# Six front stages of a hybrid network: two sequences in lockstep in a pass of their own, biases added by GpSimd

**Profile.** One profiled execution on the slowest core, in us unless ns is written; L12 is line 12 of the kernel. 1 busy time (PEld: TensorE's weight loads), 2 busy tenths in 40 slices (PEclk: granted clock), 3 DMA queues, 4 the chain that ended last, 5 costly groups with the idle time before them and its releaser, 6 DMA issues.

```text
span 5005.3 us, 56648 instructions
## 1 busy us (share of the span) xinstructions
PE 3808.3 (76%) x20278; PEld 1942.8 (39%) x20278; DVE 2255.9 (45%) x6009; ACT 1689.3 (34%) x3865; POOL 945.2 (19%) x1409
## 2 busy tenths in 40 slices
PE   4778767787678877788767777677876787777877
PEld 2334244343433434334344333433344333343333
DVE  3354433545336353364433544336443455333553
ACT  1224422244122541224412344123531235313353
POOL 0132201322013210132101321014210141101411
PEclk8778877788777797777877889678886788867888
DMA  2001200012000110002100021000110001100011
GB/s 91 1 1 30 43 26 1 0 32 41 26 1 0 38 35 26 1 0 42 31 26 1 2 41 33 24 1 5 37 33 24 1 6 37 35 22 1 6 37 33
DMA packets 80401, 108.89 MB, mean 22 GB/s; under 512 B 16865, under 2 KB 74209, under 8 KB 78690
## 3 DMA queue, kind: packets, MB, share of 16 engines
q1 hardware_dynamic: 80098, 104.98, 9.2%
HBM read 31.57 MB, written 2.10 MB: 7 GB/s over the span
## 4 chain that ended last, share of the span: by engine, by line
PE 45%; DVE 15%; issue 12%; SPq 10%; ACT 9%; DMA 4%; POOL 4%; POOLq 0%; DVEq 0%
SPq L338 10%; DVE arena L883 3%; PE banks L1344 3%; PE banks L1409 3%; PE banks L1365 3%; PE banks L1164 3%; PE banks L1323 2%; PE banks L1381 2%; PE banks L1324 2%; DMA arena<-mixed_scores 2%; PE banks L1158 2%; ACT arena L559 2%; DMA mixed_scores<-arena 2%; PE banks L1213 1%; PE banks L1073 1%
## 5 line engine op out<-in xcount | busy, mean ns | idle before, releaser
L627 ACT ACTIVATE e_hidden<-e_hidden 128x448 f32<-128x448 f32 (+15 forms) x512 | 334.5, 656 | 646.7 <-DVE e_hidden L973 646.6
L1381 PE MATMUL banks<-e_hidden,weights_e 128*64 128x32 f32 (+15 forms) x2048 | 402.4, 479 | 45.6 <-ACT e_hidden L627 45.6
L973 DVE TENSOR_TENSOR e_hidden<-banks,e_hidden_table 128x448 f32<-128x448 f32 (+15 forms) x512 | 366.8, 721 | 155.9 <-PE banks L1365 155.7
L391 POOL TENSOR_TENSOR rstd<-var_plus_eps,constants 128x4 f32<-128x4 f32 x80 | 81.1, 1014 | 1616.9 <-DVE var_plus_eps L749 1616.9
L457 POOL TENSOR_TENSOR arena<-arena,weights_e 128x160 f32<-128x160 f32 (+7 forms) x256 | 198.8, 778 | 826.6 <-PE banks L1365 826.4
L1365 PE MATMUL banks<-arena,weights_e 32*64 32x192 f32 (+7 forms) x2048 | 231.8, 532 | 133.0 <-DMA arena<-mixed_scores 120.4
L1073 PE MATMUL banks<-weights_a,x_normed 128*128 128x128 f32 x256 | 78.8, 460 | 284.5 <-DVE x_normed L753 284.5
L1013 DVE TENSOR_TENSOR x<-banks,x 128x128 f32<-128x128 f32 x32 | 9.3, 292 | 601.0 <-PE banks L1416 601.0
L500 ACT ACTIVATE x_normed_feature<-banks 128x256 f32<-128x256 f32 x144 | 53.0, 379 | 630.7 <-PE banks L1073 623.7
L457 POOL TENSOR_TENSOR mixed_scores<-mixed_scores,weights_e 128x32 f32<-128x32 f32 (+7 forms) x256 | 140.5, 552 | 577.5 <-PE banks L1365 577.5
L1381 PEld LDWEIGHTS banks<-e_hidden,weights_e 128*64 128x64 f32 x2048 | 118.8, 159 | 319.8 <-ACT e_hidden L627 185.3
(11 more groups left out here) (282 smaller groups left out, 7556.6 us busy)
## 6 DMA issues: line engine op xcount, KB each, us to landing
mixed_scores<-w_proj_dram SPq DMA_DIRECT2D x8, 2560.0 KB, 9.9
arena<-mixed_scores SPq DMA_DIRECT2D x32, 256.0 KB
arena<-mixed_scores SPq DMA_DIRECT2D x32, 240.0 KB
arena<-mixed_scores SPq DMA_DIRECT2D x32, 224.0 KB
arena<-mixed_scores SPq DMA_DIRECT2D x32, 208.0 KB
mixed_scores<-arena SPq DMA_DIRECT2D x32, 192.0 KB
mixed_scores<-arena SPq DMA_DIRECT2D x32, 176.0 KB
mixed_scores<-arena SPq DMA_DIRECT2D x32, 160.0 KB
```

The costliest lines, as they stand in the source:

```text
L627: A(hid, hid, ACT.Gelu).then_inc(e_gelu, 1)
L973: V_.tensor_tensor(e_hidden[:, n % 2, :, 0:w], PS[:, k:k + 2, 0:w], e_hidden_table[:, :, at:at + w], ALU.add).then_inc(e_hadd, 1)
L1381: ins = mm(PS[at:at + 64, 6 + n % 2, 0:width(ib, g)], W["e_mix_back"][:, P * half + at:P * half + at + 64], e_hidden[:, n % 2, half, 0:wid ...
```

**Starting point.**

| what | before |
|---|---|
| median of 3 runs | 5003.93 us (4996.88 to 5020.15) |
| profiled execution, its own time | 5007.04 us |
| its span | 5005.3 us |
| PE busy (matmul) | 3808.3 us, 76% |
| DVE busy | 2255.9 us, 45% |
| ACT busy | 1689.3 us, 34% |
| GpSimd busy | 945.2 us, 19% |
| chain that ended last | PE 45%, DVE 15%, issue 12%, SP queue 10%, ACT 9%, DMA 4%, GpSimd 4% |

**Task.**

```python
x = linear_attention(ln(x))       # 16 heads, elu features, then a GELU MLP, two layer norms
x = x + mixture(ln(x))            # 32 experts of rank 16, the two nearest prototypes
x = x + causal_attention(ln(x))   # 16 heads of 8, rope, softmax
x = x + mixture(ln(x))
x = x + phase_memory(ln(x))       # short convolution, 8 chunks of sin/cos and prefix sums
x = x + adapted_linear(ln(x))     # 128 x 128 with a low-rank addition, bias d_b
x = x + mixed_attention(ln(x))    # 16 heads of 64, an MLP over the heads of each score, softmax
x = x + adapted_linear(ln(x))
```

**Change tried.** The loop is split in two. The first pass runs the six front stages on pairs of sequences: each engine's stream alternates, instruction group by instruction group, between sequence 0 and sequence 1 of the pair, each with its own SBUF slot and four of the eight PSUM banks. The two share every semaphore, whose counts then step by two (`at`). At the end of a pair the residuals are stored to DRAM (`after_front`). The second pass takes one sequence at a time from there through the mixed attention and the last linear stage, whose code is otherwise as before. Four banks need other bank plans in the front stages: the scores of the causal attention have one set of four banks instead of two, its transposed scores two banks instead of six. The one-row bias matmuls go from both passes: the biases are copied to all rows in the setup; GpSimd adds four in the front and one in the last stage to the residual while PE works, and DVE adds the value bias of the causal attention as it evicts. The diff, cut to its core:

```diff
+        class Slot:
+
+
+            def __init__(self, s):
+                self.s = s
+                t = carve(SLOT * s, SLOT * (s + 1))
...
+            def bank(self, k):
+                return PS[:, 4 * self.s + k, :]
+
+            def y_tile(self, tt):
+                return self.bank(tt // 2)[:, D * (tt % 2):D * (tt % 2 + 1)]
+
+            def y_half(self, half):
+                return self.bank(half)[:, 0:2 * D].rearrange("p (t d) -> p t d", t=2)
...
+        def at(n, s):
+
+            return 2 * n - 1 + s
+
+        def lockstep(phase):
+
+            for _ in zip_longest(phase(slots[0]), phase(slots[1])):
+                pass
+
...
+                def add_bias(transposed, normed, t, bias):
+
+                    pool.wait_ge(tr_in, at(normed, s))
+                    if transposed:
+                        pool.wait_ge(tr_psum, at(transposed, s))
+                    G.tensor_tensor(t, t, bias.unsqueeze(1).to_broadcast([P, TT, D]), ALU.add).then_inc(biased, 1)
+                    yield
...
+                yield from ln(0)
+                yield from add_bias(TT, TT, z.XN, a_bo)
+                yield from ln(1)
+                yield from add_bias(2 * TT, 2 * TT, z.a_r, a_b2)
+                yield from ln(2)
+                yield from mixture(0, 3)
+                yield from ln(4)
+                yield from add_bias(0, 4 * TT, z.X, b_bo)
+                for q in range(4 * TT):
...
+            with pool.Fori(0, PAIRS) as p:
+                lockstep(front_sequence)
+                pool.drain().then_inc(sequence_ended, 1)
+                pool.wait_ge(sequence_go, p + 1)
...
+            def pair(p, load_next):
+                if load_next:
+                    sp.wait_ge(x_shifted, at(1, 1))
+                    load_pair(p + 1)
+                sp.wait_ge(x_done, at(1, 1))
+                for z in slots:
+                    sp.dma_start(tokens(front_pairs[bass.ds(p, 1), z.s]), z.X).then_inc(front_stored, 16)
+                sp.wait_ge(sequence_ended, 4)
+                for s in front:
+                    sp.sem_clear(s)
+                sp.sem_inc(sequence_go, 1)
...
             def load_x(b):
-                sp.dma_start(x_in, x[bass.ds(b, 1)].rearrange("o (t p) d -> p (o t) d", p=P)).then_inc(x_loaded, 16)
...
+                sp.dma_start(x_in, tokens(after_front[bass.ds(b, 1)])).then_inc(x_loaded, 16)
...
+            with sp.Fori(0, PAIRS - 1) as p:
+                pair(p, True)
+            pair(PAIRS - 1, False)
+            sp.wait_ge(front_stored, 16 * B)
+            load_x(0)
+            with sp.Fori(0, B - 1) as b:
+                sequence(b, True)
...
+                        for k in range(4):
+                            e = 4 * q + k
+                            act.wait_ge(b_st, at(e + 1, s))
+                            if q >= 2 and k == 0:
+                                act.wait_ge(b_pv, at(q - 1, s))
+                            A(z.b_pT[:, e % 8, 0:w], z.bank(e % 2)[:, 0:w], ACT.Exp, scale=B_SCALE).then_inc(b_exp, 1)
+                            yield
...
+                def settle(ins):
+
+                    count[0] += 1
+                    n = count[0]
+                    ins.then_inc(dve_step, 1)
+                    yield
+                    dve.wait_ge(dve_step, at(n, s))
...
+                def add_y(y_no, dst=X, src=X, after=0):
+
+                    if after:
+                        dve.wait_ge(biased, at(after, s))
+                    for half in range(2):
+                        tiles = slice(2 * half, 2 * half + 2)
+                        dve.wait_ge(y_psum, at(2 * (y_no - 1) + half + 1, s))
+                        yield from settle(V_.tensor_tensor(dst[:, tiles, :], z.y_half(half), src[:, tiles, :], ALU.add))
+                        for tt in range(2 * half, 2 * half + 2):
+                            ins = V_.bn_stats(stats[:, tt, :], dst[:, tt, :])
+                    yield from settle(ins)
...
+            mm(PS[:, 1, 0:4 * D], R["ones"], row_tile[:, P:P + 4 * D], start=True, stop=True)
+            mm(PS[:, 2, 0:D], R["ones"], row_tile[:, P + 4 * D:P + 5 * D], start=True, stop=True).then_inc(setup_pe, 1)
...
+                    for t, (ib, j, n) in enumerate(SCORE_SETS):
+                        w = P * (ib + 1)
+                        for k in range(n):
+                            for r in range(4):
+                                if t and k == 0:
+                                    pe.wait_ge(b_max, at(4 * (t - 1) + r + 1, s))
+                                rows_ = head_rows(r)
+                                mm(bank(r)[:, w * k:w * (k + 1)], b_qm[rows_, j + k, P * ib:P * (ib + 1)], b_k[rows_, 0:w],
+                                   start=k == 0, stop=False)
+                        for r in range(4):
+                            diag = bank(r)[:, 0:n * w].rearrange("p (n w) -> p n w", n=n)[:, :, P * ib:P * (ib + 1)]
+                            mm(diag, ident_bf, causal_mask.unsqueeze(1).to_broadcast([P, n, P]), start=False, stop=True).then_inc(b_sc, 1)
+                            yield
...
+                    def scores_T(q):
+
+                        j, jb = step_of(q)
+                        w = T - P * jb
+                        for k in range(4):
+                            e, rows_ = 4 * q + k, head_rows(row_tile_of(k, s))
+                            if e >= 2:
+                                pe.wait_ge(b_exp, at(e - 1, s))
+                            mm(bank(e % 2)[:, 0:w], b_k[rows_, P * jb:P * (jb + 1)], b_qm[rows_, j, P * jb:T], start=True, stop=False)
+                            mm(bank(e % 2)[:, 0:w], maxima_pick[rows_, j:j + 1].to_broadcast([QUARTER, P]), z.b_maxT[rows_, P * jb:T],
+                               start=False, stop=True).then_inc(b_st, 1)
+                            yield
...
+                        ins = mm(z.y_tile(tt), tok(z.b_oT, tt), W["b_out"], start=True, stop=True)
...
-                for tt in range(TT):
-                    v = PS[:, 4, D * tt:D * (tt + 1)]
-                    mm(v, tok(XT, tt), W["b_v"], start=True, stop=False)
-                    ins = mm(v, R["ones"], R["b_bv"], start=False, stop=True)
-                ins.then_inc(b_proj, 1)
...
-                def scores_T(q):
-
-                    j, jb = step_of(q)
-                    w = T - P * jb
-                    for r in range(4):
-                        e = 4 * q + r
-                        if e >= 6:
-                            pe.wait_ge(b_exp, e - 5)
-                        rows_ = head_rows(r)
-                        mm(PS[:, e % 6, 0:w], b_k[rows_, P * jb:P * (jb + 1)], b_qm[rows_, j, P * jb:T], start=True, stop=False)
-                        mm(PS[:, e % 6, 0:w], maxima_pick[rows_, j:j + 1].to_broadcast([QUARTER, P]), b_maxT[rows_, P * jb:T],
-                           start=False, stop=True).then_inc(b_st, 1)
-
...
             with pe.Fori(0, B) as b:
-                linear_attention()
-                if last >= 2:
-                    mixture(0, 2)
-                if last >= 3:
-                    causal_attention()
-                if last >= 4:
-                    mixture(1, 4)
-                if last >= 5:
-                    phase_memory()
-                if last >= 6:
-                    adapted_linear(6)
-                if last >= 7:
-                    pe.drain().then_inc(front_done, 1)
-                    mixed_attention()
-                if last >= 8:
-                    adapted_linear(8)
+                mixed_attention()
+                adapted_linear(1)
                 pe.drain().then_inc(sequence_ended, 1)
-                pe.wait_ge(sequence_go, b + 1)
```

More of the change, by code:

```diff
@@ L108, in build @@
                 at += n
-        row_tile = sb("rows", ROW_WIDTH, parts=1)
+        row_tile = work[0:1, WORK - ROW_WIDTH:]
         R, at = {}, 0
         for name, n in ROWS:
-            R[name] = row_tile[0:1, at:at + n]
+            R[name] = row_tile[:, at:at + n]
             at += n
@@ L118, in build @@
         head_pick = sb("b_head_pick", 4)
-        def natural(v):
-            return v.rearrange("p (a d b) -> p b a d", a=2, d=B_HD)
+        bias_tile = sb("biases_on_all_rows", (5, D))
+        a_bo, a_b2, b_bv, b_bo, d_b = (bias_tile[:, j, :] for j in range(5))
         f_proto2 = sb("f_proto_squared", N_EXPERT)
@@ L135, in build, with carve @@
         half_pi, one_col, neg_half = const[:, 0:1], const[:, 1:2], const[:, 2:6]
[L138 to L155, removed]
+        PS = ctx.enter_context(nc.psum_tensor("banks", [P, 8, 512], F32))
+        after_front = nc.dram_tensor("after_front", [B, T, D], F32, kind="Internal").ap()
+        def carve(start, stop):
+            at = [start]
             def take(*shape):
                 n = int(np.prod(shape))
-                v = arena[:, at[0]:at[0] + n]
+                v = work[:, at[0]:at[0] + n]
                 at[0] += n
-                assert at[0] <= ARENA
+                assert at[0] <= stop, (at[0], stop)
```

(176 more changed lines are left out.)

1390 lines of the change are left out of this document (699 added, 691 removed).

**After the run.** The edit saved 5.9% of the run time.

| what | before | after |
|---|---|---|
| median | 5011.09 us (4 runs) | 4710.72 us (4709.59 to 4718.67, 4 runs) |
| ratio, 95% interval | | 0.9406 [0.9379, 0.9434] |
| span of the profiled execution | 5005.3 us | 4717.0 us |
| PE / DVE / ACT / GpSimd busy, us | 3808.3 / 2255.9 / 1689.3 / 945.2 | 3651.8 / 2249.8 / 1674.9 / 1019.8 |
| instructions | 56648 | 55676 |

The change gains 300 us, 6%; 4480 us was predicted, and the range ended at 4690. These are windows of the kernel after that answer to the earlier trace rows: the front of the second pair, its causal attention and its phase memory (two sequences each, from norm to norm), and the mixed attention of one sequence in the second pass.

A forecast was written before the change was run, and what follows sets the result against it. It took the front as bound by a chain of short steps with engines waiting, none saturated. Sum: 5004 - 610 (overlap) + 40 (barriers) + 15 (reloaded statistics, hand-over) = 4449 us; leaning 30 us to less overlap, 4480, between 4300 and 4690.

The forecast's parts named there:

- The front leaves gaps that a second sequence can fill: Six front stages: no engine saturated in 301.5 us; a pair's front costs about 450 us instead of 603, four pairs save 610.
- short-step stages: Front stages other than causal attention and phase memory: mostly latency with PE at a low clock; 185 us a pair instead of 281.
- The causal attention of a pair takes 150 us instead of 190: Causal attention: two sequences need 58 us of ACT exponentials, 56 of DVE reductions, about 36 for the rest; roughly 150 us.
- The bias matmuls give nothing back: One-row bias matmuls: removing them counted as nothing, because the steps around them wait; GpSimd has room for the additions.
- The phase memory cannot go under 99 us and takes 115: Phase memory: DVE busy 49.5 of 66 us, so a pair cannot go under 99; taken as 115 us instead of 132.
- The borders between pairs cost about 10 us: Four more barriers with longer semaphore clearing: about 10 us each, by 6.4 us idle at a sequence's start; 40 us in all.
- The mixed attention stays as it is: Mixed attention with the closing linear stage, 316 us a sequence: claimed unchanged.

**Why the direction was right and the size wrong.**

The main cause of the measured gain is in two parts. Moving the biases from one-row matmuls to GpSimd and DVE, alone in the kernel before, took it from 5010.88 to 4851.48 us: 159 us. Put back into the changed kernel, the matmuls cost 129 us. The lockstep pass with its second pass brings the rest, 140 to 170 us. That rest is a small difference of two large terms: run in turns on the same halved banks the kernel takes 5510.87 us, so alternating earns 800 us, while the halved banks and the pass form cost some 660 us (5510.87 - 4851.48). Both terms hold a change of the clock: in turns the two loops of the causal attention ran at a granted clock of 0.50, before at 0.84 and 0.99, in the lockstep at 0.63 and 0.85.

- *The front leaves gaps that a second sequence can fill.* Right for the short-step stages, but less than I summed. From norm to norm a pair takes 56.9 us in the linear attention where two sequences took 78.3, 53.3 and 49.7 us in the mixtures instead of 72.1 and 63.8. I had put these stages together at 185 us a pair, 281 before; they took about 202 us (527.9 less 194.1 for the causal attention, 122.9 for the phase memory and 8.9 for the border), some of that gain being the biases'. With the bias matmuls back on PE they took about 222 us (552.6 less 197.5, 123.2 and 9.5). This term too was mis-sized, by 17 us a pair.
- *The causal attention of a pair takes 150 us instead of 190.* This is the step that failed: it took 194.1 us. I had given two sequences the bare busy time of their limiting engine, 56 us of reductions and 58 us of exponentials. The maxima loop took 78.9 us and the exponential loop 81.9 us; the rest of the stage, put at 36 us, took 33.3 us. Against the 114 us assumed that is 47 us a pair, 187 us in all, more than the 21 us by which the range was missed. The maxima loop lost to the order of the alternation: PE put the score matmuls of one sequence between the mask matmuls of the other, and DVE waited. With PE and DVE changing sequence only after a whole set of four banks, nothing else altered, it took 49.3 us, 48.5 of them reductions, and the kernel 4591.62 us. The exponential loop had never run at ACT's pace: before, ACT was busy 23.9 of its 33.3 us, and the row of the exponentials in the page before showed 96.1 us of idle time ahead of 179.1 us of exponentials. That row should have been read to the end. Four row tiles of one sequence back to back, in shared banks, brought the loop from 81.9 to 70.8 us and the kernel to 4689.31 us; two loops of before took 66.6 us.
- *The bias matmuls give nothing back.* Wrong too, to the other side: 159 us. I took them for filling in a chain that waits elsewhere, but they stood in the chain, between the last real matmul and the addition on DVE that waits for the output tile, and they slow the real ones: at the output of the linear attention PE takes 2.05 us for a pair in the changed kernel and 9.18 us with the bias matmuls put back. The two errors partly cancel, which is luck: with the 159 us counted, the forecast would have been lower still.
- *The phase memory cannot go under 99 us and takes 115.* Nearly: 122.9 us, since DVE's own work grew from 49.5 us for one sequence to 109.3 for two, more than twice. One of its two prefix sums (scans) grew: 2.22 us each, 16 in a pair, against 1.20 us before and 1.20 us with the sequences in turns. Why is open: it runs beside a product on GpSimd in all three.
- *The borders between pairs cost about 10 us.* Right: 8.9 us, and 6.3 us between sequences of the second pass.
- *The mixed attention stays as it is.* Right: windows of 316 us hold the same work in both kernels, PE busy 252.8 before and 244.4 us after, without the bias matmuls of the last stage. From norm to norm the mixed attention took 298.8 us before and 301.1 us after.

The Trainium skill ("TensorE: Matmul & The Clock Gate", Why this matters for your kernels) says that a matmul of 32 rows takes as long as one of 128 and that the gain of few rows lies in tiles that run at once. The trace shows the same for one row: with the bias matmuls put back, 0.48 us for two of one row, 0.49 us for the two of 128 rows beside them. No run here tries tiles that run at once.

**What to carry to other kernels.**

Before two independent streams are interleaved, ask of each loop what it already overlaps: one that runs at the pace of its limiting engine has no gaps to give, and an alternation finer than its unit of work (here a set of four banks) opens gaps that were not there: 78.9 against 49.3 us in the same banks. A bias by a matmul of ones is not free because it has one row; where it closes an accumulation that another engine waits for, add the bias to the other operand on an engine with room. And count the parts of a combined change by themselves: here the part that looked minor made about half of the gain.

**What the hardware showed.**

With the same 311 matmul records, and PE busy in 92 and 93% of the loop, the maxima loop ran at a granted clock of 0.63 with the fine alternation and of 0.95 with the coarse one, means between the levels of 1.2 and 2.4 GHz. In the slower loop PE's rows are interrupted: eight score matmuls stretch over 4.04 us in one round, held by reductions, and over 1.66 us where they are not. A high busy share of PE is thus no sign that the clock is granted: matmuls at the lower level fill more of the time with the same work. The bias matmuls show it as well: with them the granted clock at the output of the linear attention fell from 1.00 to 0.50 in the midst of matmuls that kept PE busy all along (3.28 of 3.30 us before the fall, 5.90 of 5.90 us behind it).
